# One attention kernel: the key-major half of each image a step later, its row maxima sent in one piece, the mask on VectorE

**Trace summary.** How to read it: one execution, slowest core, us unless ns; L and a number is a source line. 1 busy time by engine, 2 the same in 40 slices (tenths; PEclk the granted TensorE clock), 3 DMA queues, 4 the chain that set the end, 5 groups by cost and what they waited for, 6 DMA issues and landing times.

```text
span 389.7 us, 8326 instructions
## 1 busy us (share of the span) xinstructions
PE 319.6 (82%) x2828; PEld 230.5 (59%) x2828; DVE 247.3 (63%) x844; ACT 204.4 (52%) x419; POOL 178.9 (46%) x373
## 2 busy tenths in 40 slices
PE   0932179798777999999999999999999898688554
PEld 0921149566655667676777667677766454366343
DVE  3100013246469378789778878977987977664685
ACT  1300013433555586668668666866865543644752
POOL 4777600000020575585576558557655834452110
PEclk9965559999899899999999999999999988979856
DMA  8711100300641224333432322343242230000027
GB/s 178 205 20 19 19 2 10 81 2 1 90 95 61 65 76 111 75 97 79 103 91 72 108 74 96 82 103 92 68 109 75 89 87 3 2 2 3 0 75 250
DMA packets 28205, 27.94 MB, mean 72 GB/s; under 512 B 7424, under 2 KB 27902, under 8 KB 28164
## 3 DMA queue, kind: packets, MB, share of 16 engines
q1 hardware_dynamic: 24804, 24.82, 23.5%
q0 software_dynamic: 1184, 1.58, 1.8%
q10 hardware_dynamic: 2176, 1.01, 1.5%
HBM read 4.98 MB, written 3.15 MB: 21 GB/s over the span
## 4 chain that ended last, share of the span: by engine, by line
PE 73%; issue 8%; DVE 6%; ACT 6%; POOL 2%; DMA 2%; SPq 0%; ACTq 0%; DVEq 0%; POOLq 0%
PE bank L1050 8%; PE bank L1306 7%; PE bank L1284 5%; PE bank L1240 5%; PE bank L1174 4%; PE bank L1232 3%; PE bank L1198 3%; PE bank L1288 3%; PE bank L1215 3%; PE bank L1187 3%; PE bank L1217 3%; PE bank L1309 3%; PE bank L1151 2%; PE bank L1267 2%; PE bank L1193 2%
## 5 line engine op out<-in xcount | busy, mean ns | idle before, releaser
L513 ACT ACTIVATE PT<-bank 128x512 f32<-128x512 f32 x144 | 82.0, 594 | 18.0 <-PE bank L1288 16.7
L352 POOL TENSOR_SCALAR_AFFINE_SELECT PT<-PT 128x256 f32<-128x256 f32 x144 | 66.7, 476 | 0.0
L330 POOL TENSOR_TENSOR PART<-RES,PART 128x256 bf16<-128x256 f32 (+1 forms) x31 | 28.1, 906 | 78.3 <-ACT PART L507 78.3
L1050 PE MATMUL bank<-X,OH 128*128 128x192 f32 x128 | 31.2, 384 | 32.5 <-issue 23.4
L348 POOL TENSOR_TENSOR CARRY<-CARRY 1x1 f32<-1x1 f32 x96 | 17.7, 185 | 82.1 <-ACT PT L513 81.6
L774 DVE CUSTOM_DVE_ANT_0 X<-bank,MASKV 128x128 f32<-128x128 f32 (+1 forms) x128 | 37.9, 354 | 21.5 <-PE bank L1240 11.4
L1050 PEld LDWEIGHTS bank<-X,OH 128*128 128x128 f32 x128 | 26.4, 229 | 36.7 <-issue 27.6
L780 DVE TENSOR_REDUCE MX<-bank 128x2 f32<-128x512 f32 x64 | 43.1, 675 | 1.8 <-PE bank L1244 1.7
L691 DVE TENSOR_SCALAR OH<-IR,IOTA 128x1024 f32<-128x1024 int32 x8 | 5.9, 764 | 53.1 <-remote 37.1
L1240 PE MATMUL bank<-KS,QS 96*128 96x256 bf16 x192 | 36.8, 276 | 2.7 <-DVE MX L774 2.6
L325 POOL DMA_INDIRECT G<-x,I x32 | 30.6, 958 | 9.8 <-issue 9.8
(11 more groups left out here) (151 smaller groups left out, 723.9 us busy)
## 6 DMA issues: line engine op xcount, KB each, us to landing
QS<-PART SPq DMA_DIRECT2D x96, 96.0 KB, 3.3
KS<-PART SPq DMA_DIRECT2D x93, 96.0 KB, 3.4
out<-HT SPq DMA_DIRECT2D x8, 384.0 KB, 3.6
X<-x SPq DMA_DIRECT2D x8, 96.0 KB
QS<-MT SPq DMA_DIRECT2D x48, 4.0 KB
G<-x,I POOLq DMA_INDIRECT x34
IR<-ix1r SPq DMA_DIRECT2D x1, 512.0 KB
WFS<-wft ACTq DMA_DIRECT2D x2, 144.0 KB
```

Of the source, the lines that this page charges most:

```text
L330: pool.tensor_tensor(parts(b)[2][:, ROUNDS[w], :], RES[:, ROUNDS[w], :], parts(b)[1][:, ROUNDS[w], :], ALU.subtract).then_inc(p2_ok, 1)
L352: pool.affine_select(out=e, in_=e, compare_op=ALU.is_ge, fill=0.0, base=0, pattern=[[0, n], [1, P]], channel_multiplier=-1).then_inc(cut_o ...
L513: nc.scalar.activation(PT[:, v, :], BANK[T_BANK[(SU * par + v) % 2]][:, :], ACT.Exp, scale=SCALE).then_inc(exp_ok, 1)
L1050: ins = nc.tensor.matmul(BANK[4 + j // 2][:, (j % 2) * F1 * B:(j % 2 + 1) * F1 * B], OH[s % OHRING][:, j * P:(j + 1) * P], X1[:, s, :], st ...
```

**Starting point.**

| what | value |
|---|---|
| time, median of 3 runs | 390.54 us (389.9 to 391.02) |
| the profiled execution's own time | 391.55 us |
| its span | 389.7 us |
| PE busy | 319.6 us (82%) |
| DVE busy | 247.3 us (63%) |
| ACT busy | 204.4 us (52%) |
| POOL busy | 178.9 us (46%) |
| chain that ended last | PE 73%, issue 8%, DVE 6%, ACT 6% |

**Reference program.**

```python
h = tok(x)                                    # (16, 256, 192)
qkv = (layernorm(h) @ W_attn + b_attn)        # 12 heads of 16
scores = einsum('bqhd,bkhd->bhqk', q, k) / 4  # causal mask: -inf above the diagonal
attn = softmax(scores, axis=-1)
h = h + einsum('bhqk,bkhd->bqhd', attn, v) @ W_proj + b_proj
n = layernorm(h)                              # 21 logits a token, ten choices down a tree
h = h + onehot_coefficients(gelu(n @ weights_in.T)) @ weights_out
```

**Modification.** The query-major units of image b now run beside all nine key-major units of image b-1 (d in the code). The maxima of all twelve heads are split, turned, copied and sent in one piece at the end of a step. `row_max` adds the mask in the same VectorE pass for all heads (before, for the first four heads only), and the mask matmuls and the tile `MASKQ` go. `QS` and `KS` have four buffers instead of three; the scratch tile `JUNK` lies in `C6`. The values' bank and the third projection's bank change places (`MA` and `O_BANK[1]`), and the third weighted sum lies in `MA`. On every engine the order within a step is new. The first step has no key-major unit, and the epilogue has all nine of the last image.

Buffers, DMA queue, GpSimd, ScalarE and VectorE:

```diff
-        QS = [sb(f"QS{i}", [KM, H, S], bf16) for i in range(RING)]
-        KS = [sb(f"KS{i}", [KM, H, S], bf16) for i in range(RING)]
+        QS = [sb(f"QS{i}", [KM, H, S], bf16) for i in range(RING - 1)]
+        KS = [sb(f"KS{i}", [KM, H, S], bf16) for i in range(RING - 1)]
         VA = [sb(f"VA{i}", [P, TT, H, 32]) for i in range(VRING)]
         MX = sb("MX", [P, TT, H])
-        MP = sb("MP", [P, G, TT, 2, HG], bf16)
-        MT = sb("MT", [2 * HG, G, S], bf16)
+        MP = sb("MP", [P, TT, 2, H], bf16)
+        MT = sb("MT", [2 * H, S], bf16)
         OB = sb("OB", [P, G, S // SQ, SQ])
         RC = sb("RC", [P, G, S // SQ])
         ON = sb("ON", [P, (S + P) // SQ, SQ])
...
         PT = sb("PT", [P, SU, 512])
+        C6 = sb("C6", [P, NT, KO], bf16)
+        JUNK = C6[:, :, :].rearrange("p t k -> p (t k)")
+        QS.append(sb("QSL", [KM, H, S], bf16))
+        KS.append(sb("KSL", [KM, H, S], bf16))
...
             for n in range(B):
                 b, f = Image(0, n), Image(0, n + 1)
                 if n + 1 < B:
-                    if n > 1:
-                        sp.wait_ge(st_ps, SU * (n - 1))
+                    if n > 2:
+                        sp.wait_ge(st_ps, SU * (n - 2))
+                    stack(f, 0, 1)
                     stack(f, 0, 0)
-                    stack(f, 1, 1)
-                    stack(f, 0, 1)
-                maxima(b, 0)
-                if n + 1 < B:
+                    stack(f, 0, 2)
                     stack(f, 1, 0)
                     stack(f, 1, 2)
-                maxima(b, 1)
-                if n + 1 < B:
-                    stack(f, 0, 2)
-                maxima(b, 2)
+                    stack(f, 1, 1)
+                maxima(b)
...
                 biased(b)
                 if not b.first:
+                    causal(b - 1, 0, 0)
+                    causal(b - 1, 0, 1)
+                    causal(b - 1, 1, 0)
+                    causal(b - 1, 1, 1)
                     causal(b - 1, 2, 0)
                     causal(b - 1, 2, 1)
                 if f.off < B:
                     low(f, 0)
-                causal(b, 0, 0)
-                causal(b, 0, 1)
+                if not b.first:
+                    normalise(b - 1)
                 if f.off < B:
                     low(f, 1)
-                causal(b, 1, 0)
...
+                act.wait_ge(mt_ps, b.count(1, 1))
+                nc.scalar.copy(MT[:, :], BANK[O_BANK[1]][0:2 * H, 0:S // 2].bitcast(bf16)).then_inc(mt_ok, 1)
 
             def step(b, par):
-                f = b + 2
+                f, d = b + 2, b - 1
                 has_front, has_ahead = f.off < B, f.off + 1 < B
                 if has_ahead:
                     norm(f + 1)
+                exp(d, 1 - par, 0)
+                exp(d, 1 - par, 1)
                 if has_front:
                     values(f)
+                exp(d, 1 - par, 2)
+                exp(d, 1 - par, 3)
+                if has_front:
                     first_part(f, 0)
-                maxima(b, 0)
-                exp(b - 1, 1 - par, 6)
-                if has_front:
-                    first_part(f, 1)
-                exp(b - 1, 1 - par, 7)
-                exp(b - 1, 1 - par, 8)
-                maxima(b, 1)
+                exp(d, 1 - par, 4)
+                exp(d, 1 - par, 5)
                 if has_ahead:
                     front(f + 1)
+                exp(d, 1 - par, 6)
+                exp(d, 1 - par, 7)
+                exp(d, 1 - par, 8)
                 if has_front:
                     middle(f, 0)
-                exp(b, par, 0)
-                exp(b, par, 1)
-                exp(b, par, 2)
+                    first_part(f, 1)
+                maxima(b)
                 if has_front:
                     middle(f, 1)
-                maxima(b, 2)
-                exp(b, par, 3)
-                exp(b, par, 4)
-                exp(b, par, 5)
 
             first, second = Image(0, 0), Image(0, 1)
...
-                        dve.wait_ge(ld_late, 16 * N_LATE)
-                    t, keys, heads = (0, P, HG) if r == 0 else (1, S, 2)
-                    for j in range(heads):
-                        h = j if r == 0 else 2 * (r - 1) + j
-                        n = (2 * r + j) * S if r else j * P
-                        ins = nc.vector.tensor_tensor_reduce(JUNK[:, n:n + keys], bank[:, j * keys:(j + 1) * keys], MASKV[:, S - keys:S], 1.0, LOWEST,
-                                                             ALU.add, ALU.max, MX[:, t, h:h + 1])
-                    ins.then_inc(max_ok, 1)
-                elif r == 0:
-                    nc.vector.reduce_max(MX[:, 0, HG * g:HG * (g + 1)], bank[:, :].rearrange("p (h k) -> p h k", h=4), AX.X).then_inc(max_ok, 1)
-                else:
-                    nc.vector.reduce_max(MX[:, 1, HG * g + 2 * r - 2:HG * g + 2 * r], bank[:, :].rearrange("p (h k) -> p h k", h=2), AX.X).then_inc(max_ok, 1)
+                t, keys, heads = (0, P, HG) if r == 0 else (1, S, 2)
+                for j in range(heads):
+                    h = HG * g + (j if r == 0 else 2 * (r - 1) + j)
+                    n = u % 6 * 512 + j * keys
+                    ins = nc.vector.tensor_tensor_reduce(JUNK[:, n:n + keys], bank[:, j * keys:(j + 1) * keys], MASKV[:, S - keys:S], 1.0, LOWEST,
+                                                         ALU.add, ALU.max, MX[:, t, h:h + 1])
+                ins.then_inc(max_ok, 1)
 
             def rest(b, w):
...
                     nc.vector.bn_aggr(MV[:, TT * b.off + t, :], ST2[:, t, :]).then_inc(mv2_ok, 1)
 
             def step(b, par):
-                f = b + 2
+                f, d = b + 2, b - 1
                 has_front, has_old = f.off < B, b.off >= 2
                 row_max(b, par, 0)
+                if has_old:
+                    heads_by_row(b - 2)
                 row_max(b, par, 1)
                 row_max(b, par, 2)
-                minus_max(b, 0)
                 row_max(b, par, 3)
                 row_max(b, par, 4)
+                row_max(b, par, 5)
                 if has_front:
                     rest(f, 0)
-                row_max(b, par, 5)
-                minus_max(b, 1)
                 row_max(b, par, 6)
+                row_max(b, par, 7)
+                row_max(b, par, 8)
+                minus_max(b)
+                if has_old:
+                    residual(b - 2)
                 if has_front:
                     rest(f, 1)
-                row_max(b, par, 7)
+                heads_by_token(d, False)
+                heads_by_token(d, True)
+                over_sums(d)
                 if has_old:
-                    heads_by_row(b - 2)
-                row_max(b, par, 8)
-                minus_max(b, 2)
-                heads_by_token(b - 1, False)
-                heads_by_token(b - 1, True)
-                over_sums(b - 1)
-                if has_old:
-                    residual(b - 2)
                     residual_statistics(b - 2)
 
             first, second = Image(0, 0), Image(0, 1)
```

TensorE:

```diff
-                    if g == 0:
-                        ins.then_inc(s_ps, 1)
-                        return
-                    nc.tensor.matmul(bank[:, :], IDB[:, :], MASKQ[:, :, :].rearrange("p a k -> p (a k)"), start=False, stop=True).then_inc(s_ps, 1)
+                        ins = nc.tensor.matmul(bank[:, j * P:(j + 1) * P], QS[b.off % RING][0:KQ, h, 0:P], KS[b.off % RING][0:KQ, h, 0:P], start=j == 0, stop=j == HG - 1)
...
                         h = HG * g + 2 * (r - 1) + j
-                        ins = nc.tensor.matmul(bank[:, j * S:(j + 1) * S], QS[b.off % RING][0:KQ, h, P:S], KS[b.off % RING][0:KQ, h, :], start=j == 0, stop=g == 0 and j == 1)
-                    if g == 0:
-                        ins.then_inc(s_ps, 1)
-                        return
-                    nc.tensor.matmul(bank[:, :].rearrange("p (h k) -> p h k", h=2)[:, :, P:S], IDB[:, :], MASKQ[:, 0:2, :],
-                                     start=False, stop=True).then_inc(s_ps, 1)
...
+                        ins = nc.tensor.matmul(bank[:, j * S:(j + 1) * S], QS[b.off % RING][0:KQ, h, P:S], KS[b.off % RING][0:KQ, h, :], start=j == 0, stop=j == 1)
+                ins.then_inc(s_ps, 1)
+
+            def max_t(b):
...
-                    ins = nc.tensor.transpose(BANK[M_BANK[g]][0:2 * HG, t * P // 2:(t + 1) * P // 2].bitcast(bf16),
-                                              MP[:, g, t, :, :].rearrange("p a h -> p (a h)"), IDB[:, :])
+                    ins = nc.tensor.transpose(BANK[O_BANK[1]][0:2 * H, t * P // 2:(t + 1) * P // 2].bitcast(bf16),
+                                              MP[:, t, :, :].rearrange("p a h -> p (a h)"), IDB[:, :])
                 ins.then_inc(mt_ps, 1)
 
...
                 scores(b, par, 1)
                 if has_front:
                     third_wide(f)
+                    narrow(f)
+                scores_t(d, 1 - par, 0)
                 scores(b, par, 2)
-                if has_front:
```

(164 more changed lines are left out.)

64 lines of the change are left out of this document (22 added, 42 removed).

**After the run.** The kernel now needs 1.5% more time.

The kernel after takes 396.59 us (median of 10 runs, 394.92 to 397.99), the kernel before in the same sessions 391.19 us (10 runs). The ratio is 1.0148, with a 95% interval of 1.012 to 1.0176: the change made the kernel slower by 1.5%.

A forecast was written before the change was run, and what follows sets the result against it. TensorE was taken to bound the middle of the run. 390.5 - 9 (twelve steps) - 3 (first step) - 4 (last two steps) + 3 (epilogue) = 377.5 us, between 368 and 388.

The forecast's parts named there:

- the small subtractions: On VectorE: two pairs of them go, against about 0.6 to 0.9 us added by the masked passes.
- TensorE bounds the old step, and its own work falls to about 12.5 us: Mid-run: TensorE is busy for all of 50 us, an image takes 13.66 us; its own work falls to about 12.5 us.
- VectorE's sum hardly moves and stays just under TensorE's: Per step: masked passes add about 0.6 to 0.9 us, two pairs of small subtractions go; VectorE stays just under TensorE.
- A full step falls by 0.75 us, 9 us in twelve: Middle steps: TensorE waits a little, so each falls by 0.75 us, not 1.1; 12 of them give 9 us.
- the chain through ScalarE: Within a step: nine exponentials start after the wide and narrow projections; with cut and last weighted sum, about 12.9 us.
- A mask matmul taken off TensorE is its 0.22 us won: Per step on TensorE: a 512-column mask matmul holds 0.22 us; two, and four of half the width, save 0.88 us.
- The first step gets 3 us shorter: At the start of the run: the first step loses six units of the key-major half, 3 us.
- The last two steps get 4 us shorter, by the trip of the maxima over a DMA: Last two steps: they lose the maxima-to-scores round trip over a DMA, which no projection work covers there, 4 us.
- The epilogue pays 3 us: At the end of the run: the epilogue gets six more exponentials, partly hidden, costing 3 us.
- The way to a slower time that the prediction named: Whole run: ScalarE-GpSimd-VectorE chain at 13.66 us or more, clock dips, six epilogue exponentials at 0.6 us: 394 us; slower 0.11.

**Why the prediction was wrong.**

Forecast were 377.5 us and a chance of 0.84 for faster; the kernel went from 391.2 to 396.6 us, 1.5% slower (1.2 to 1.8%).

**The main cause** is a wait that the forecast didn't have; it put the small subtractions at their count and said that VectorE's sum hardly moves. The maxima are now split once, at the end of a step, just when GpSimd runs its cut passes and a subtraction of its own back to back. The second instruction of the split reads two operands in SBUF, and took 1.35 us where 0.18 us is its length; the first took 0.45 us. VectorE sat in it, and TensorE waited for VectorE. With one wait more, so that GpSimd's last cut of the step came behind the split, the instruction took 0.18 us, the step fell from 13.50 to 12.61 us, and the kernel became 1.0% faster than before (386.0 against 388.9 us, ratio 0.990). That is about half of the miss: the forecast was a ratio of 0.967, and 1.015 was measured. The other half lies at the two ends of the run, below. The page "SBUF — State Buffer" of the Trainium skill, section "Who interferes with whom", states that a VectorE instruction with two SBUF inputs contends with a GpSimd instruction that reads SBUF, and that one with at most one SBUF input outside the two-port modes doesn't. The traces agree with the first for the instruction with two SBUF operands, 1.35 us, and with the second for a masked pass, with one operand in SBUF and one in PSUM, 0.42 us as always beside a running cut. The first subtraction has one SBUF operand and waited too, 0.45 us beside a cut against 0.18 us at its shortest. By that statement it would have to run in a two-port mode, which no trace here shows.

Point by point:

- **TensorE bounds the old step, and its own work falls to about 12.5 us.** The second half is right: with the wait gone TensorE is busy for 138.0 us of 140, 12.4 us in a step of 12.61 us. The first is too simple. TensorE showed no gap in 140 us before, but the old kernel with the mask matmuls off TensorE has a longer step and not a shorter one, 13.87 us instead of 13.66 us.
- **VectorE's sum hardly moves and stays just under TensorE's.** This is the step that failed. By its busy time in the windows of 140 us VectorE went from 11.5 us a step (117.7 / 140 x 13.66) to 12.7 us (132.0 / 140 x 13.50). Without the wait it is 11.7 us (129.4 / 140 x 12.61): the longer passes and the saved subtractions do cancel nearly, as forecast. What was missed, and put at nothing, is how long one instruction lasts when another engine is in its way: 1.35 us for 0.18 us.
- **A full step falls by 0.75 us, 9 us in twelve.** It fell by 0.16 us, and ten steps gave 1.6 us. With the wait gone it falls by 1.05 us, more than forecast; the chain through ScalarE, which I had put at 12.9 us, didn't bind.
- **A mask matmul taken off TensorE is its 0.22 us won.** Wrong as a way of counting. The old kernel with only the mask moved was 1.0% slower, its step 13.87 us instead of 13.66 us: by the waits in the trace, VectorE's longer passes held the two score banks. In the new order, with little or no wait for GpSimd in either, the step is 12.61 us with the mask on VectorE and 12.81 us with it on TensorE.
- **The first step gets 3 us shorter.** It got 0.7 us longer in this profile and some 2 us longer in four other profiles with the new order, and the next two got 2.5 us longer together. Its maxima must all be split before one transpose, and TensorE stood idle for 4.84 us for that; behind the wait its granted clock was 0.56 of full speed for 5 us, near the lower of its two levels (1.2 of 2.4 GHz), and four projection matmuls took 2.02 us. With that gap filled by matmuls whose result nobody reads they took 1.08 us and the second step 13.69 instead of 15.58 us, though the whole run was no faster.
- **The last two steps get 4 us shorter, by the trip of the maxima over a DMA.** The last but one kept its length, 13.97 us against 14.03 us, and had 13.49 us even with the wait for GpSimd gone. The trip wasn't saved. In the kernel before, TensorE shows no wait for a DMA in these steps; in the kernel after, the first key-major unit of each waits 1.02 us for just this DMA. The 4 us had no row behind them. The clock from 309 to 323 us was 0.76 of full speed, against 0.88 before; with six units of the last image left out, which changes nothing up to there, it was 0.88, and the step took 13.50 us. What else holds this step wasn't tried.
- **The epilogue pays 3 us.** With the last step it paid 5.6 us. Without the six extra units of the last image that stretch went from 73.2 to 68.1 us, against 67.6 us before, in a profile with a higher clock there; the whole run gained 0.7%, or 2.8 us. So they are the main part, of a size between 2.8 and 5.1 us. ScalarE does their exponentials in one row, VectorE being busy for 0.7 of 8 us beside them, and TensorE reaches the units only behind a wait of 2.58 us for the last projection. Another order there wasn't tried.

The way to a slower time that the prediction named, 394 us with a step of 13.66 us or more through ScalarE, GpSimd and VectorE, came near in its number. The step hardly shortened (13.50 us), the epilogue paid for the six units, and the mean granted clock of the profiled executions fell from 0.901 to 0.885. It didn't have the wait of one instruction that held the step. What remains open is how much of the 0.7 us in the first step and the 2.5 us in the second and third each run pays: the clock in the prologue moved between profiles, and the third step was 14.42 us in one and 13.50 us in another of the same code up to there.

**What to carry to other kernels.**

When a change gathers small VectorE instructions in one place, look at what GpSimd does at that moment: one with two SBUF operands can wait out a row of GpSimd passes, and a semaphore that sends GpSimd second can win that back. Work moved from a busy engine to one that is 84% busy is not free even where the sums fit, if the two exchange buffers. And a pipeline made one stage longer is paid at its ends: count the last item's work as exposed until the order of the epilogue shows what it can hide behind, and the first wait as one that also costs clock.

**What the runs showed of the hardware.**

- The second subtraction began at 238.83 us, during a GpSimd instruction, and ended at 240.18 us, behind two more that followed without a gap (238.88 to 239.51, 239.48 to 240.14). So it waited for more than the instruction that ran when it came. In the first step it came at 129.17 us, beside a GpSimd instruction of 1.18 us that another followed at once (130.11), and there it ended at 130.18 us and didn't wait for the second. How the turn is decided isn't shown.
- Whether it waits at all hung on tenths of a microsecond: 1.35 us in every middle step of the kernel after, 0.33 us with the mask back on TensorE, 0.18 us with GpSimd held back.
- A gap of 4.84 us on TensorE was followed by a granted clock of 0.56 of full speed for the next 5 us (near 1.2 of 2.4 GHz), and of 1.00 when the gap was filled.
